# A quantised layer inside a four-layer mixer on one core: small products and table loads placed elsewhere, maxima and roundings reordered between engines

**Profiler page.** How to read it: one execution, slowest core, us unless ns; L and a number is a source line. 1 busy time by engine, 2 the same in 40 slices (tenths; PEclk the granted TensorE clock), 3 DMA queues, 4 the chain that set the end, 5 groups by cost and what they waited for, 6 DMA issues and landing times.

```text
span 818.9 us, 12915 instructions
## 1 busy us (share of the span) xinstructions
PE 582.1 (71%) x3591; PEld 501.1 (61%) x3591; DVE 575.5 (70%) x1374; ACT 469.3 (57%) x1060; POOL 267.0 (33%) x269
## 2 busy tenths in 40 slices
PE   6559999999999977769400026656755879999860
PEld 6458998999899966648300014534534668777650
DVE  6789776767676655649888876787743766677762
ACT  4645665666565624549795947766432456665540
POOL 0777763001720037000000001140577720076274
PEclk9999999999999998969755558999755879999995
DMA  9939542113411022000000022000012312345342
GB/s 338 357 105 319 169 113 59 48 30 80 102 52 44 20 59 52 10 0 1 0 0 0 0 79 75 2 1 0 33 52 90 103 56 83 87 124 145 97 138 62
DMA packets 67248, 65.25 MB, mean 80 GB/s; under 512 B 8304, under 2 KB 56944, under 8 KB 67184
## 3 DMA queue, kind: packets, MB, share of 16 engines
q1 hardware_dynamic: 58992, 47.52, 18.7%
q0 software_dynamic: 8192, 16.92, 7.3%
HBM read 31.34 MB, written 33.07 MB: 79 GB/s over the span
## 4 chain that ended last, share of the span: by engine, by line
PE 44%; DVE 21%; ACT 15%; issue 7%; POOL 7%; DMA 5%; SPq 0%; POOLq 0%; DVEq 0%; ACTq 0%
PE bank L568 4%; POOL xrows L1972 4%; PE bank L556 3%; ACT gate_s L1080 3%; DMA xg<-xrows 3%; ACT gate_s L1092 3%; PE bank L547 3%; PE bank L549 3%; PE bank L548 3%; PE bank L865 3%; PE bank L591 2%; POOL xrows L1937 2%; PE bank L504 2%; PE bank L845 1%; PE bank L843 1%
## 5 line engine op out<-in xcount | busy, mean ns | idle before, releaser
L1951 POOL DMA_INDIRECT hrow<-yrows,idx x64 | 62.9, 982 | 159.6 <-DMA yrows<-ysb 141.0
L1985 POOL DMA_INDIRECT hsrow<-yrows,idx x64 | 60.7, 948 | 89.3 <-DMA yrows<-ysb 70.4
L1937 POOL DMA_INDIRECT xrows<-hrow,idx x64 | 66.3, 1036 | 40.6 <-DVE idx L1330 21.4
L568 PE MATMUL bank<-wall,hT_hi 128*128 (+1 forms) x255 | 78.4, 342 | 0.6 <-DVE wall L1295 0.6
L1972 POOL DMA_INDIRECT xrows<-hsrow,idx x64 | 62.0, 968 | 47.5 <-DVE idx L1330 28.4
L1991 POOL TENSOR_TENSOR wall<-wall_raw,wall 128x512 fp32r<-128x512 f32 x8 | 10.0, 1275 | 206.4 <-ACT wall L1165 206.4
L865 PE MATMUL bank<-wall,hT_hi 128*128 x170 | 62.0, 365 | 12.6 <-DVE hT_lo L1858 8.4
L1446 DVE SCALAR_TENSOR_TENSOR h<-bank,xg,silu 128x352 f32<-128x352 f32 x85 | 49.4, 582 | 21.8 <-ACT silu L980 18.1
L680 PE MATMUL bank<-con,tiny 128*1 128x128 f32 x5 | 1.9, 373 | 85.4 <-DVE tiny L1592 85.4
L1853 DVE TENSOR_TENSOR h<-bank,gelu 128x256 f32<-128x256 f32 x85 | 36.0, 423 | 33.6 <-ACT gelu L1233 29.5
L980 ACT ACTIVATE silu<-bank,xg 128x352 f32<-128x352 f32 x85 | 48.2, 567 | 15.8 <-PE bank L549 15.7
(11 more groups left out here) (318 smaller groups left out, 2033.7 us busy)
## 6 DMA issues: line engine op xcount, KB each, us to landing
yrows<-ysb SPq DMA_DIRECT2D x170, 64.0 KB
xrows<-zeros SPq DMA_DIRECT2D x11, 792.0 KB, 9.0
xg<-xrows SPq DMA_DIRECT2D x19, 264.0 KB, 3.0
xg<-xrows SPq DMA_DIRECT2D x19, 256.0 KB, 3.2
wall_raw<-in_w_up SPq DMA_DIRECT2D x8, 352.0 KB, 10.7
tok<-in_x SPq DMA_DIRECT2D x4, 512.0 KB, 8.7
wall_raw<-in_w SPq DMA_DIRECT2D x2, 1024.0 KB, 6.7
out<-orow SPq DMA_DIRECT2D x8, 256.0 KB, 2.2
```

Of the source, the lines that this page charges most:

```text
L568: last = pe.matmul(y, hT_hi[0:rows, n % 2, at], weights(n, rows, DOWN0 + 2 * P * c, 2 * P), start=(c == 0), stop=(c == 2))
L1937: nc.gpsimd.indirect_dma_start(out=xrows[c], out_offset=bass.IndirectOffsetOnAxis(ap=idx[:, k, s:s + 1], axis=0), in_=hrow[:, s, :], in_of ...
L1951: nc.gpsimd.indirect_dma_start(out=yg[:, k, s - STEP0[c], :], out_offset=None, in_=yrows[c], in_offset=bass.IndirectOffsetOnAxis(ap=idx[:, ...
L1985: nc.gpsimd.indirect_dma_start(out=yg3[q % 4][:, k, j, :], out_offset=None, in_=yrows3[c], in_offset=bass.IndirectOffsetOnAxis(ap=idx[:, k ...
```

**Starting point.**

| what | value |
|---|---|
| time, median of 3 (lowest, highest) | 817.52 us (817.40, 820.29) |
| the profiled execution: its own time, its span | 820.68 us, 818.9 us |
| busy in the span: TensorE, VectorE, ScalarE, GpSimd | 582.1, 575.5, 469.3, 267.0 us |
| chain that ended last, by engine | PE 44%, DVE 21%, ACT 15%, issue 7%, POOL 7%, DMA 5% |
| granted TensorE clock, mean of the span | 0.867 |

**Computes.**

```python
def act_qdq(x):                       # 16 bits, one scale for the whole tensor
    scale = jnp.maximum(jnp.max(jnp.abs(x)) / qmax, 1e-12)
    return jnp.clip(jnp.round(x / scale), -qmax - 1.0, qmax) * scale
x = act_qdq(x)                        # x: output of the 32-step LSTM, 128 x 32 x 128
up = act_qdq(x @ lpbq_dequant(w_up).T)
gate = act_qdq(x @ lpbq_dequant(w_gate).T)
sig = fixed_qdq_u16(jax.nn.sigmoid(gate))
gate = act_qdq(gate * sig)
o = act_qdq(gate * up)
return o @ lpbq_dequant(w_down).T
# layer 2: d = rsqrt((ys*ys) @ (weight*weight) + EPS); rhs rounded to int8 with one scale per column
```

**Patch.**

- The square root, the cast, and the small products that feed them stand ahead of or beside the search for the maximum of x, and so does the load of the sigmoid's table; the five small operations on `rhsT` move into the last LSTM steps.
- TensorE has dummy products (`keep_awake`) around that search (2 and 7) and 8 after the last maximum.
- The up maxima of blocks 6 and 7 are taken after KG; up roundings 0 to 6 go to ScalarE (4 of them behind the sigmoids, 3 in the last round); block 0 of the last round is rounded by VectorE.
- The chains from a maximum to its factor have fewer operations; the reciprocal of `dmod` stands after KO; some loops are unrolled.

```diff
--- before.py
+++ after.py
@@ -190,7 +190,7 @@
         EPS_RMS, MAG, EPS_L2, NMAG = range(4)
         B1H, B3H, LEAK2 = 8, 9, 10
         WARM = 11
-        INVX, KU, KG, SG, KGS, SGS, KO, SO, SX, SU, TMP, TMP2, RSC = range(16, 29)
+        INVX, KU, KG, SG, KGS, SGS, KO, SO, SX, SU, TMP, TMP2, RSC, SXQ, SGQ, SOQ = range(16, 32)
 
         banks = [ctx.enter_context(nc.psum_tensor(f"bank{i}", [P, 512], F32)) for i in range(8)]
         GV, Y, BC, Z, TP = banks[0:4], banks[4], banks[5], banks[6], banks[7]
@@ -618,10 +618,10 @@
                 if 2 <= n < NTT + 2:
                     down0(n - 2)
 
-            def keep_awake(products):
+            def keep_awake(products, bank=GV[3], side=wx_hi[:, 0:P], rows=wx_hi[:]):
 
                 for _ in range(products):
-                    pe.matmul(GV[3][:, :], wx_hi[:, 0:P], wx_hi[:], start=True, stop=True)
+                    pe.matmul(bank[:, :], side, rows, start=True, stop=True)
 
             def gate_inputs(s):
 
@@ -682,7 +682,12 @@
                 pe.matmul(TP[:, P:P + 1], cst("ones")[0:1, :], tiny[0:1, TMP2:TMP2 + 1],
                           start=True, stop=True).then_inc(max_mm, 1)
 
+            pe.wait_ge(prep_in, 1)
+            pe.matmul(GV[3][:, 0:P], f1[:, 0, :], f1[:, 1, :], start=True, stop=True)
+            pe.transpose(GV[3][:, P:2 * P], f1[:, 2, :], ident).then_inc(prep_mm, 1)
+            keep_awake(2, GV[2])
             spread_max()
+            keep_awake(7, GV[2])
 
             def up_gate(i, b):
 
@@ -693,17 +698,16 @@
                             xq_hi[:, b, :], xq_lo[:, b, :]).then_inc(ug_mm, 1)
 
             pe.wait_ge(l1_lo_done, 3)
+            pe.wait_ge(prep_act, 1)
             up_gate(0, 0)
-
-            pe.wait_ge(prep_in, 1)
-            pe.matmul(Z[:, 0:P], f1[:, 0, :], f1[:, 1, :], start=True, stop=True)
-            pe.transpose(Z[:, P:2 * P], f1[:, 2, :], ident).then_inc(prep_mm, 1)
             up_gate(1, 1)
             with pe.Fori(1, NB // 2) as i:
                 up_gate(2 * i, 0)
                 up_gate(2 * i + 1, 1)
             for _ in range(4):
                 spread_max()
+            pe.wait_ge(ug_copied, 6 * NB)
+            keep_awake(8, GV[3], l1_hi[:, 0, :], l1_hi[:, 0:4, :].rearrange("p n d -> p (n d)"))
 
             def tile(bank, j):
                 return bank[:, j * P:(j + 1) * P]
@@ -1047,6 +1051,10 @@
                     high_l1(TURN_L1.index(s))
 
 
+            act.wait_ge(prep_mm, 1)
+            nc.scalar.activation(dmod[:], GV[3][:, 0:P], ACT.Sqrt, bias=col(EPS_L2))
+            nc.scalar.copy(rhs_q[:], GV[3][:, P:2 * P]).then_inc(prep_act, 1)
+            nc.scalar.activation(col(WARM), col(EPS_RMS), ACT.Sigmoid)
             act.wait_ge(factor_done, 1)
 
             def states(i):
@@ -1064,9 +1072,6 @@
             states(0)
             states(1)
             states(2)
-            act.wait_ge(prep_mm, 1)
-            nc.scalar.activation(dmod[:], Z[:, 0:P], ACT.Sqrt, bias=col(EPS_L2))
-            nc.scalar.copy(rhs_q[:], Z[:, P:2 * P]).then_inc(prep_act, 1)
             with act.Fori(0, NB - 3) as i:
                 states(i + 3)
                 keep_ug(i)
@@ -1091,7 +1096,11 @@
                 act.wait_ge(gt_done, rounds)
                 nc.scalar.activation(at, at, ACT.Identity, bias=col(NMAG)).then_inc(signal, 1)
 
-            nc.scalar.activation(col(WARM), col(EPS_RMS), ACT.Sigmoid)
+            def rounded_up(i):
+
+                at = up_s[:, block_of(i, 3 * N)]
+                nc.scalar.activation(at, at, ACT.Identity, scale=col(KU), bias=col(MAG)).then_inc(ut_done, 1)
+
             act.wait_ge(factor_done, 2)
             rounded(0, KG)
             unshifted(0, 1, g_done)
@@ -1102,14 +1111,17 @@
                     rounded(i + 1, KG)
                 unshifted(i, i + 1, g_done)
                 sigmoid(i, i % 2)
+            act.wait_ge(factor_done, 3)
+            for i in range(4):
+                rounded_up(i)
             act.wait_ge(factor_done, 4)
-            rounded(0, KGS)
-            unshifted(0, NB + 1, g2_done)
             rounded(1, KGS)
             for i in range(1, NB):
                 if i + 1 < NB:
                     rounded(i + 1, KGS)
-                unshifted(i, NB + i + 1, g2_done)
+                unshifted(i, NB + i, g2_done)
+                if i in (2, 3, 4):
+                    rounded_up(i + 2)
             act.wait_ge(factor_done, 5)
             nc.scalar.copy(hT[:, 0:P], prm("condT")).then_inc(rstate_done, 1)
             act.nop().then_inc(rgate_done, 1)
@@ -1579,29 +1591,48 @@
             low_x1(TAIL_PARTS[TAIL[0]])
             for s in TAIL:
                 step_t(s)
+                if s == S - 4:
+                    link(dve, dve.tensor_scalar(ysT[:], prm("condT"), P ** -0.5, None, ALU.mult))
+                    link(dve, dve.tensor_scalar(col(LEAK2), prm("alpha"), -2.0, 2.0, ALU.mult, ALU.add))
+                if s == S - 3:
+                    link(dve, dve.tensor_reduce(col(TMP), prm("rhsT"), X, ALU.max, apply_absolute_value=True))
+                    link(dve, dve.tensor_scalar(col(RSC), col(TMP), TINY, 1.0 / 127.0, ALU.max, ALU.mult))
+                    link(dve, dve.reciprocal(col(TMP), col(RSC)))
+                    link(dve, dve.tensor_scalar(f1[:, 2, :], prm("rhsT"), col(TMP), MAGIC, ALU.mult, ALU.add))
+                    link(dve, dve.tensor_scalar(f1[:, 2, :], f1[:, 2, :], MAGIC, None, ALU.subtract))
                 if s == S - 2:
-                    link(dve, dve.tensor_scalar(ysT[:], prm("condT"), P ** -0.5, None, ALU.mult))
-                    link(dve, dve.tensor_tensor(f1[:, 0, :], ysT[:], ysT[:], ALU.mult))
-                    link(dve, dve.tensor_tensor(f1[:, 1, :], prm("l2w"), prm("l2w"), ALU.mult))
+                    dve.tensor_tensor(f1[:, 0, :], ysT[:], ysT[:], ALU.mult)
+                    dve.tensor_tensor(f1[:, 1, :], prm("l2w"), prm("l2w"), ALU.mult).then_inc(prep_in, 1)
             counted = [0]
 
-            def whole_max(columns_at):
+            def max_of_columns(columns_at):
 
                 counted[0] += 1
-                n = counted[0]
                 dve.tensor_reduce(col(TMP), columns_at, X, ALU.max).then_inc(max_col, 1)
-                dve.wait_ge(max_turned, n)
+
+            def max_of_row():
+
+                dve.wait_ge(max_turned, counted[0])
                 dve.tensor_reduce(tiny[0:1, TMP2:TMP2 + 1], TP[0:1, 0:P], X, ALU.max).then_inc(max_row, 1)
-                dve.wait_ge(max_mm, n)
+
+            def whole_max():
+
+                dve.wait_ge(max_mm, counted[0])
                 return TP[:, P:P + 1]
 
+            def scale_of(scale, by, factor, times):
+
+                link(dve, dve.tensor_scalar(col(scale), whole_max(), col(by), TINY, ALU.mult, ALU.max))
+                link(dve, dve.reciprocal(col(TMP), col(scale)))
+                dve.tensor_scalar(col(factor), col(TMP), col(times), None, ALU.mult).then_inc(factor_done, 1)
 
             dve.wait_ge(part_max, NB)
-            m = whole_max(maxima[:, 0:NB])
-            link(dve, dve.tensor_scalar(col(SX), m, 0.5 / Q16, TINY, ALU.mult, ALU.max))
-            link(dve, dve.reciprocal(col(TMP), col(SX)))
-            dve.tensor_scalar(col(INVX), col(TMP), 0.5, None, ALU.mult).then_inc(factor_done, 1)
-            dve.wait_ge(factor_done, 1)
+            max_of_columns(maxima[:, 0:NB])
+            max_of_row()
+            link(dve, dve.tensor_scalar(col(SX), whole_max(), 1.0 / Q16, 2.0 * TINY, ALU.mult, ALU.max))
+            dve.reciprocal(col(INVX), col(SX)).then_inc(factor_done, 1)
+            link(dve, dve.tensor_scalar(col(SX), col(SX), 0.5, None, ALU.mult))
+            link(dve, dve.tensor_scalar(col(SXQ), col(SX), 1.0 / Q16, None, ALU.mult))
 
             def parts_of_x(i, b):
                 at = slice(i * N + P, (i + 1) * N + P) if isinstance(i, int) else bass.ds(i * N + P, N)
@@ -1619,44 +1650,25 @@
                 dve.tensor_reduce(maxima[:, at], rows[:, block_of(i, 3 * N)], X, ALU.max,
                                   apply_absolute_value=True).then_inc(part_max, 1)
 
-            def block_b(i, b, ahead=True):
-
-                maximum_of(i, 0, up_s)
-                if ahead:
-                    parts_of_x(i + 2, b)
-                maximum_of(i, 1, gate_s)
-
+            LATE_UP = (NB - 2, NB - 1)
             parts_of_x(0, 0)
             parts_of_x(1, 1)
-            link(dve, dve.tensor_reduce(col(TMP), prm("rhsT"), X, ALU.max, apply_absolute_value=True))
-            link(dve, dve.tensor_scalar(col(RSC), col(TMP), TINY, 1.0 / 127.0, ALU.max, ALU.mult))
-            link(dve, dve.reciprocal(col(TMP), col(RSC)))
-            link(dve, dve.tensor_scalar(f1[:, 2, :], prm("rhsT"), col(TMP), MAGIC, ALU.mult, ALU.add))
-            dve.tensor_scalar(f1[:, 2, :], f1[:, 2, :], MAGIC, None, ALU.subtract).then_inc(prep_in, 1)
-            link(dve, dve.tensor_scalar(col(LEAK2), prm("alpha"), -2.0, 2.0, ALU.mult, ALU.add))
-            with dve.Fori(0, NB // 2 - 1) as i:
```

(88 more changed lines are left out.)

**After the run.** Run time went down by 1.0%.

The changed kernel took 810.42 us (median of 4; 804.79 to 815.19), the kernel before 818.55 us beside it. The ratio is 0.9899, 95% interval 0.9872 to 0.9927: 8.3 us faster (0.0101 x 818.55), by 6.0 to 10.5.

A forecast was written before the change was run, and what follows sets the result against it. Bound by ScalarE's copies and TensorE's products up to KG, ScalarE's passes up to KGS, VectorE up to KO. Terms 5.5 + 1.4 + 0.8 + 0.5 - 0.4 = 7.8 us gave 809.7 us, range 806.5 to 813.5.

The forecast's parts named there:

- The main cause: Layer start: ScalarE's first copy (364.50) waits for the root's products behind block 0; moved early, copies start from about 357.5.
- 5.5 us up to the last copy: Layer start to last copy: copies follow block 0's products, last copy at 391 to 392 instead of 397.03, 5.5 us gained.
- Table loads may push the rounding back by 0.2 us: Ahead of rounding x: two table loads of 1.28 us, root and cast fill idle time, perhaps delaying rounding 0.2 us.
- 1.4 us from the two maxima put off and the reciprocal gone: Last copy to first gate rounding: two up maxima of 1.74 us put off and reciprocal gone give another 1.4 us.
- The sigmoid round stays, the last round grows by 0.2 us: Round up to KGS stays ScalarE's at 47.1 us; last round, 33.1 us from factor to last maximum, 0.2 us longer.
- Shorter chains, 0.8 us: Chains from a maximum to its factor: shorter ones give 0.8 us.
- A raised clock before layer 2, perhaps 0.5 us: Before layer 2: dummy products raise the clock and give perhaps 0.5 us.
- The way to slower: Layer 2: additional products cost clock, some 20 us at 0.50, TensorE 10 us more, 820 us; slower by over 0.5%: 0.02.

**Why the prediction was right, and which steps were off.**

The forecast was 809.7 us, 7.8 below before, faster by over 0.5% at 0.88; 810.42 us were measured, 8.3 us below before by the ratio. The mechanism was the forecast one. That the two times lie within 0.7 us is in part luck: the four runs of the changed kernel lie from 804.79 to 815.19 us, and of the parts forecast for the layer, 7.3 us together, its traces show 8.7.

Distances below are between marks in one trace of each kernel: the last `tcell` of the LSTM, ScalarE's first rounding of x, its first copy, the end of its last copy, its first gate rounding with the factor KG, the first with KGS, and the copy of `condT` that opens layer 2.

**The main cause.** ScalarE stood still before its first copy: a square root waited there for two small products that TensorE had behind 18 large ones. ScalarE's rows and TensorE's in the kernel before:

```profile
355.88 1.28 ACT L1068 ACT_TABLE_LOAD   x1
363.37 0.37 ACT L1068 ACTIVATE dmod<-bank,tiny 128x128 f32<-128x128 f32 x1 [6.21 <-PE bank L700]
```

```profile
362.84 0.38 PE L699 MATMUL bank<-f 128*128 128x128 f32 x2
363.06 0.27 PE L700 MATMUL bank<-con,f 128*128 128x128 f32 x1
```

In the changed kernel the first copy follows the first rounding of x by 3.3 us, not 10.9, and first rounding to last copy takes 36.7 us, not 43.4: 6.7 of the 8.7 us that the quantised layer lost in the traces. Moving the root, the cast and their products early is what opens this. Done alone in the kernel before, it shortened the layer by 6.0 us in its trace (37.95 us for that stretch); undone alone in the changed kernel, it put 4.3 us back into the stretch. As to the whole kernel, it gave 2.5 us alone (interval 0.9 to 4.0), and taking it out cost 3.5 us, the difference of two ratios whose intervals just touch. So it is the largest single part in the traces, while the times, which hold the scatter of later stages, show it at 2.5 to 3.5 of 8.3 us. The time of the kernel with it alone lies 3.5 us above what its one trace would give. Its traced execution took 814.03 us and that of the kernel before 820.68, 6.7 apart where the medians beside each other are 3.2 apart; which part of the kernel varies so between executions is open. A second kernel whose trace has the same 129.4 us for the layer (it adds the nine dummy products around the search) came out 6.6 us faster than before.

**"5.5 us up to the last copy."** It measured 6.7. The mechanism was right, the term too small by 1.2: it assumed some 37.9 us from first rounding to last copy, which is what the layer takes when block 0 starts at the low clock (37.95 us). In the changed kernel's trace the clock stood at 1.00 throughout. That goes with the nine dummy products around the search, but not reliably: with these taken out the stretch was 38.5 us, block 0 starting at the low clock. With them it was 36.66 us, and 36.65 and 36.97 in two kernels that differ from the changed one elsewhere (the up maxima in their old order; the eight later dummies taken out). Yet added to the kernel before together with the early root, they did not keep the clock up, and the stretch was 37.96 us, as without any. They are worth between nothing and about 2 us.

**"Table loads may push the rounding back by 0.2 us."** Against the kernel before they did not: from the LSTM to the rounding it took 3.55 us before and 3.57 after. But they did cost something. The sigmoid's load and its small activation came last, ending at 351.86 while the factor was there by about 351.3, and with root, cast and loads put back behind the rounding it took 3.20 us. So they ate 0.37 us that a faster search had won: its turn and spread by TensorE ran at the higher clock, and one VectorE operation had gone.

**"1.4 us from the two maxima put off and the reciprocal gone."** From the last copy to the first gate rounding it fell by 1.56 us, from 5.59 to 4.03. The size was right and half of the reason wrong: with the maxima back in their old place it is still 4.01 us. By the rows, what counted was the reciprocal of 0.94 us and the rest of that chain (4.97 us with the reciprocal still there and the copies early); no run moved the reciprocal alone. VectorE was no longer behind ScalarE and had idle time for both maxima.

**"The sigmoid round stays, the last round grows by 0.2 us."** Both held: 47.10 to 46.85 us, and 33.11 to 33.33 us from KGS to the last maximum. Giving roundings to ScalarE bought nothing to be seen there, though no run undid it alone. In place of four roundings of together 3.81 us VectorE has two passes for block 0 and one late rounding (1.02, 0.96 and 1.01 us), and it waits for `gate_s` as long as before: 0.48, 0.86 and 1.16 us where it was 2.50 us at once.

**"Shorter chains, 0.8 us."** 0.25 us from the first gate rounding to KGS and 0.44 us from the last maximum to layer 2 (2.72 to 2.28) are 0.7, beside what the chain up to KG gave inside the 1.56 us above.

**"A raised clock before layer 2, perhaps 0.5 us."** The clock rose, the gain is not settled. In the 20 us behind the mark that opens layer 2 it was 0.79 to 0.90 in the four traces of kernels with the eight dummies and 0.68 or 0.69 in the four without. In the kernels that differ by these dummies alone, block 2 had its down product added to x after 25.32 us with them and 25.29 without, as in the kernel before (25.31). Over all eight traces it was 25.0 us with them and 25.6 without, on average.

**The way to slower** (the additional products cost clock in layer 2) did not undo the gain, but it is not refuted, and the traces lean its way. From 45 to 95 us behind the same mark the clock was 0.71 to 0.81 with the eight dummies and 0.86 in all four kernels without. The twelfth addition to x, block 6's, came at 79.3, 80.7, 84.2 and 84.9 us with them and at 80.1 to 80.6 without, and the rest of the kernel took 333.8 us against 332.8 on average. With the eight dummies alone taken out, that rest was 1.4 us shorter in the trace, while the ratio of the times was 2.1 us worse within its noise. So they may cost a microsecond or nothing; the 10 us of the forecast did not come.

**What to carry to other kernels.**

When an in-order engine takes a small operation between two large phases, look at what that operation waits for, not at what it costs. A square root of 0.37 us put ScalarE's first copy 10.86 us behind its first rounding, and 3.95 us with the root moved early and nothing else, because its input was queued behind a block of products. Put such work, and the table loads that it brings, into the wait for a global reduction, where the engine is mostly idle; here it outlasted that wait by 0.37 us. Judge each moved piece by its own stretch between two fixed marks, and count on from these marks to the end as well: deferred maxima looked useful and gave 0.0 us, roundings given to another engine left their round 0.2 us longer, nine dummy products gave 0 to 1.8 us, and eight more raised the clock where they stood and went with a lower one 45 us later.

**What the hardware showed.**

- **The clock decides the price of a turn.** A whole maximum's turn and spread by TensorE make VectorE wait 0.36 and 0.47 us at the high clock and 0.47 and 0.68 us at the low one. VectorE's rows at the first maximum of the changed kernel:

```profile
350.12 0.28 DVE L1616 TENSOR_REDUCE tiny<-bank 1x1 f32<-1x128 f32 x1 [0.36 <-PE bank L680]
350.86 0.16 DVE L1632 TENSOR_SCALAR tiny<-bank 128x1 f32<-128x1 f32 x1 [0.47 <-PE bank L682]
```

  and at its last, after TensorE had been idle for 34 us (its granted clock was 0.50 in the 12 us before layer 2):

```profile
473.27 0.28 DVE L1616 TENSOR_REDUCE tiny<-bank 1x1 f32<-1x128 f32 x1 [0.46 <-PE bank L680]
474.22 0.22 DVE L1625 TENSOR_SCALAR tiny<-bank,tiny 128x1 f32<-128x1 f32 x1 [0.68 <-PE bank L682]
```

- **The same dummies meet either clock.** The seven behind the search took 1.86, 1.88, 2.97, 3.28 and 3.35 us in the five traces that have them. The Trainium skill, TensorE: Matmul & The Clock Gate, The HAM clock gate, says that one kernel shows different numbers of products at the low clock from run to run. These traces are of five kernels, one each; they fit with it and do not test it.
- **A table switch cost 1.3 us.** From the load's start at 348.53 to the root's at 349.83 are 1.30 us, and the load began 0.02 us after the activation ahead of it. The Trainium skill, ScalarE: Activation LUTs, What ACT_TABLE_LOAD costs, has about 1283 ns for the load, as the trace does, and another 1380 ns of drain for every switch; no such time is in these rows, so the measurement stands.
- **Layer 2's later clock scatters with the eight dummies ahead of it, and not without.** But for these and for one reciprocal of VectorE that moved to its start, its code is the same in all eight kernels. From 45 to 95 us behind its start the granted clock was 0.86 in each of the four kernels without the dummies and 0.78, 0.75, 0.71 and 0.81 in those with them (the changed kernel; that with the root put back; without the nine dummies around the search; with the up maxima in their old order). The kernel that differs from the changed one by them alone is one of the four at 0.86, so the other parts of the change do not explain it. Windows of that kernel and of the one with the lowest clock:

```profile
521.48:571.48 50.00, 31.38 (x169) 23.11 (x169) 41.33 (x89) 30.72 (x65) 10.82 (x6) 0.86 0.00 0
```

```profile
523.52:573.52 50.00, 33.93 (x144) 26.14 (x143) 35.77 (x72) 29.93 (x63) 8.33 (x4) 0.71 0.00 0
```

  Why dummies raise the clock at once and go with a lower one 45 us later is open, and so is whether a second trace of each kernel would keep the order. The scatter, up to 4 us at the twelfth addition to x, is as large as most parts of this change; a small part is better read from its own stretch than from the time of the kernel.
